# Matmuls of the ones tile into unread PSUM banks, during TensorE's waits in a two-layer graph network kernel

## The chip, the cores and the metric

The kernel runs on one core of a Trainium2 chip. The time is that of one execution on the device, in microseconds (us). A core has TensorE (matmuls, results to PSUM, 8 banks of 512 floats per partition), VectorE, ScalarE, GpSimd, and SyncE, which here issues the DMAs. Each engine runs its own instructions in order and waits for the others by semaphores.

## What is computed

Two layers of a graph network on 128 nodes with 768 features, each with a layernorm, a GAT convolution, an attention mix and a feed-forward stage:

```python
edge_index = jnp.stack([src, dst])
xn = _layernorm(x, axis=-1)
x = x + _L0_gnn_ref(xn, edge_index, ...) + _L0_mix_ref(xn[None], ...)[0]
x = x + _L0_ffn_ref(_layernorm(x, axis=-1)[None], ...)[0]
xn = _layernorm(x, axis=-1)
x = x + _L1_gnn_ref(xn, edge_index, ...) + _L1_mix_ref(xn[None], ...)[0]
x = x + _L1_ffn_ref(_layernorm(x, axis=-1)[None], ...)[0]
```

The first feed-forward stage is a mixture of 8 experts and a shared one; the second routes to 4 of 64 small networks in each of 8 groups and ends in a two-layer projection.

## The kernel before

The weights come as 122 chunks of at most 128 x 3072 floats, one DMA each, into a ring of 6 slots (`raw`). Each chunk is split in two: ScalarE rounds it to `whi` (L392), VectorE writes the rest to `wlo` (L661), both rings of 3 slots. TensorE makes three products of every pair of tiles, high by high, high by low, low by high (`part3`, L1059 to L1061). `up_chunk` multiplies the transposed activations by a chunk of 512 or 256 columns, `down` adds 384-column products into two banks. A chunk's DMA waits until VectorE is done with the chunk 6 before, ScalarE's rounding until TensorE is done with the chunk 3 before.

In order, TensorE runs: the six transposes of the first layernorm's result (`transpose6`, L1083); chunks 0 to 8 (queries, keys and values of the mix, first heads of the GAT), with small products and transposes for the mix between them; the first aggregation (L1155, L1157) and the two-column products `alphas` (L1166); a loop over the other heads (`step`); the tail chunks 27 to 31 and the second GAT convolution's single head (L1132, L1136, L1266); layernorm 2; 27 steps of three chunks for the experts (`fstep`); layernorm 3; the second layer's chunks 113 to 121 with its GAT and attention; layernorm 4; the routing (L1384 and on); 32 units of the last stage; the final projection.

A layernorm is VectorE's: the residual is added out of PSUM (L840), statistics, a power on GpSimd, then xn (L674). TensorE transposes xn, ScalarE copies the result out and rounds it, VectorE makes the low part `xTl` (L678), and only then the next chunk can start (`x_split`). VectorE's other work stands in its queue in the order in which it is written: low parts of chunks, softmaxes, residuals.

The order of every engine's instructions is written out by hand. `ones` is a 128 x 128 tile of floats made by GpSimd at the start, the last of the six `consts` events follows it.

Of the kernel before, what the change touches and what calls it, by code (L numbers as in the profile page):

```python
# [16 lines left out]
P = 128  # L17
# [20 lines left out]
BF16 = mybir.dt.bfloat16  # L38
# [42 lines left out]
def build(nc, x_d, src_d, dst_d, stream_d, small_d, wqb_d, wk_d, a2b_d, ga_d, brow_d, fw_d, w1b_d, g2_d, out_d):  # L81
    with ExitStack() as ctx:
        def sb(name, shape, dt=F32):
            return ctx.enter_context(nc.sbuf_tensor(name, shape, dt))
# [4 lines left out]
        ps = ctx.enter_context(nc.psum_tensor("ps", [P, 8, 512], F32))  # L89
# [13 lines left out]
        ones = sb("ones", [P, P])  # L103
# [157 lines left out]
        def wait(eng, s, v):  # L261

            if not (isinstance(v, int) and v <= 0):
                eng.wait_ge(s, v)
# [786 lines left out]
        def _(pe):  # L1051
            mm = nc.tensor.matmul

            def ready(c):
                pe.wait_ge(lo_ready, c + 1)
# [14 lines left out]
            def down(banks, k, off, ts, sh, sl, first=False, last=False):  # L1070

                for i, t in enumerate(ts):
                    for half in range(2):
                        a = off + i * D + half * HALF
                        ins = part3(ps[:, banks[half], 0:HALF], sh[:, t * P:(t + 1) * P], sl[:, t * P:(t + 1) * P],
                                    whi[:, k % S, a:a + HALF], wlo[:, k % S, a:a + HALF],
                                    first and i == 0, last and i == len(ts) - 1)
                return ins

            def transpose6(src, n):  # L1080
                pe.wait_ge(xn_ready, n)
                for b in range(KD):
                    ins = nc.tensor.transpose(ps[:, 2 + b // 3, (b % 3) * P:(b % 3 + 1) * P], src[:, b * P:(b + 1) * P], ident[:])  # L1083
                ins.then_inc(xT_out, 1)

            def x_split(n):
                pe.wait_ge(xTh_ready, n)
                pe.wait_ge(xTl_ready, n)

            def bias(banks, row, n, first=False, last=False):  # L1090
                pe.wait_ge(brow_in, 48)
                for half in range(2):
                    ins = mm(ps[:, banks[half], 0:HALF], ones[row:row + n, :], brow[row:row + n, half * HALF:(half + 1) * HALF],
                             start=first, stop=last)
                return ins

            pe.wait_ge(consts, 6)
            transpose6(xn, 1)


            def up_chunk(c, k, n, bank):
                ready(c)
                up(ps[:, bank, 0:n], k, n, xTh, xTl).then_inc(used, 1)

            def to_rows(v):

                pe.wait_ge(mix_dve, v)
                nc.tensor.transpose(ps[0:12, 5, 128:256], mixa, ident[:]).then_inc(mix_pe, 1)
# [5 lines left out]
            def weigh(v, t):  # L1114

                pe.wait_ge(mix_act, v)
                for half in range(2):
                    ins = mm(ps[0:12, 5 + half, 0:HALF], mixa, t[:, half * HALF:(half + 1) * HALF], start=True, stop=True)
                ins.then_inc(mix_pe, 1)

            def spread(v):

                pe.wait_ge(mix_dve, v)
                for half in range(2):
                    ins = mm(ps[:, 5 + half, 0:HALF], ones[0:12, :], gqm[0:12, half * HALF:(half + 1) * HALF],
                             start=True, stop=True)
                ins.then_inc(mix_pe, 1)

            def src_spread(h, n):

                pe.wait_ge(diag_ready, n)
                mm(ps[:, 4, P:2 * P], ones[:], dg, start=True, stop=True).then_inc(E_out, 1)  # L1132

            def A_transpose(n):
                pe.wait_ge(A_ready, n)
                nc.tensor.transpose(ps[:, 4, P:2 * P], zt1, ident[:]).then_inc(AT_out, 1)  # L1136

            def h_transpose(h, d):

                pe.wait_ge(h_copied, 2 * h + 2)  # L1140
                wait(pe, hT_copied, 2 * h)
                for b in range(4):
                    nc.tensor.transpose(ps[:, 7, b * P:(b + 1) * P], hsb[:, d, b * P:(b + 1) * P], ident[:])  # L1143
                wait(pe, AT_copied, h)
                for b in range(4, 6):
                    ins = nc.tensor.transpose(ps[:, 4, (b - 2) * P:(b - 1) * P], hsb[:, d, b * P:(b + 1) * P], ident[:])
                ins.then_inc(hT_out, 1)

            def aggregate(h, d):

                pe.wait_ge(AT_copied, h + 1)
                wait(pe, y_ready, h)
                for b in range(KD):
                    out = ps[:, 2 + b // 3, (b % 3) * P:(b % 3 + 1) * P]
                    mm(out, hsb[:, d, b * P:(b + 1) * P], ATs, start=True, stop=False)  # L1155
                    r = pick[:, 6 * h + b:6 * h + b + 1] if isinstance(h, int) else pick[:, bass.ds(h * 6 + b, 1)]
                    ins = mm(out, b1s[:], r.broadcast_to([112, P]), start=False, stop=True)  # L1157
                ins.then_inc(agg_out, 1)

            def alphas(h):  # L1160

                pe.wait_ge(hT_copied, 2 * h + 2)
                for b in range(KD):
                    a = (small[:, 12 * h + 2 * b:12 * h + 2 * b + 2] if isinstance(h, int)
                         else small[:, bass.ds(h * 12 + 2 * b, 2)])
                    ins = mm(ps[:, 4, 0:2], hTs[:, b * P:(b + 1) * P], a, start=b == 0, stop=b == KD - 1)  # L1166
                ins.then_inc(al_out, 1)

            def zero_start(banks):

                for b in banks:
                    mm(ps[:, b, 0:HALF], brow[96:97, 0:P], brow[96:97, 0:HALF], start=True, stop=False)
# [19 lines left out]
            up_chunk(6, 6, 256, 1)  # L1192
            pe.wait_ge(qkv_copied, 5)
            pe.wait_ge(small_in, 16)
            h_transpose(0, 0)
            to_rows(5)
            alphas(0)
            up_chunk(7, 7, 512, 0)
            to_columns(7)
            src_spread(0, 1)  # L1200
            up_chunk(8, 8, 256, 1)
            weigh(4, qkv[:, D:2 * D])
            A_transpose(1)
            h_transpose(1, 1)
            spread(8)
            pe.wait_ge(b1_ready, 1)
            aggregate(0, 0)
            alphas(1)
# [49 lines left out]
            ready(31)  # L1258
            down((5, 6), 31, 0, (4, 5), oTh, oTl, last=True).then_inc(used, 1)
            bias((0, 1), 0, 2)  # L1260
            src_spread(8, 9)
            A_transpose(9)
            pe.wait_ge(AT_copied, 9)
            pe.wait_ge(g_copied, 1)
            for half in range(2):
# [2 lines left out]


            zero_start((5, 6))  # L1270
            transpose6(xn, 2)
            x_split(2)
            def T(j, d):

                pe.wait_ge(hh_ready, j + 1)
                wait(pe, hTl_ready, j)
                for b in range(4):
                    ins = nc.tensor.transpose(ps[:, 4, b * P:(b + 1) * P], hhb[d][:, b * P:(b + 1) * P], ident[:])  # L1278
                ins.then_inc(T_out, 1)
# [3 lines left out]
            for i in range(2 * KD):  # L1283
                t, x = i // 2, (xTh, xTl)[i % 2]
                ins = mm(ps[:, 7, 0:8], x[:, t, :].bitcast(F32), small[:, a0 + 8 * t:a0 + 8 * t + 8],
                         start=i == 0, stop=i == 2 * KD - 1)
# [18 lines left out]
            down((5, 6), L1 - 1, 0, (0, 1, 2, 3), oTh, oTl, last=True).then_inc(used, 1)  # L1305


            transpose6(xn, 3)
            x_split(3)
            up_chunk(L1, L1, 256, 5)  # L1310
            up_chunk(L1 + 1, L1 + 1, 512, 0)

            def l1(s, v):
                pe.wait_ge(s, v)
# [34 lines left out]
            tr6(qkv[:, 2 * D:3 * D], 0)  # L1349
            l1(l1_act, 12)  # L1350
            bias((2, 3), 32, 2, first=True)
            l1(A_ready, 11)
            nc.tensor.transpose(ps[:, 6, 0:P], L1Z[:, 0:P], ident[:]).then_inc(l1_pe, 1)
            l1(l1_act, 14)
# [4 lines left out]
            for b in range(2):  # L1359
                for t in range(2):  # L1360
                    ins = mm(ps[:, 7, 256 + b * P:256 + (b + 1) * P], wsm[:, 512 + 256 * t + b * P:512 + 256 * t + (b + 1) * P],
                             gT[:, t * P:(t + 1) * P], start=t == 0, stop=t == 1)
            ins.then_inc(l1_pe, 1)
            l1(l1_dve, 3)
            ready(L1 + 6)
            down((2, 3), L1 + 6, 0, (0, 1, 2), xhf, xlf).then_inc(used, 1)
# [7 lines left out]
            ins.then_inc(F_out, 1)  # L1374


            transpose6(xn, 4)
            pe.wait_ge(f_act, 1)
            pe.wait_ge(fw_in, 16)

            for g in range(2):
                for t in range(KD):
                    a = (2 * t + g) * P
                    ins = mm(ps[:, 6, g * P:(g + 1) * P], fw("P")[:, a:a + P], hTs[:, t * P:(t + 1) * P],  # L1384
                             start=t == 0, stop=t == KD - 1)
            ins.then_inc(f_pe, 1)
            pe.wait_ge(f_act, 2)
            for g in range(2):
                ins = mm(ps[:, 4, 256 * g:256 * g + 256], zT[:, g * P:(g + 1) * P], fw("C")[:, 256 * g:256 * g + 256],
                         start=True, stop=True)  # L1390
# [34 lines left out]
            for g in range(2):  # L1425
                mm(ps[:, 6 + g, 0:P], brow[96:97, 0:P], brow[96:97, 0:P], start=True, stop=False, skip_group_check=True)
            for g in range(2):
                pe.wait_ge(f_dve, 2 + g)
                for s in range(4):
                    at = 512 * g + s * P  # L1430
                    ins = nc.tensor.transpose(ps[:, 4 + g, s * P:(s + 1) * P], wcat[:, at:at + P], ident[:])
                ins.then_inc(f_pe, 1)
# [146 lines left out]
```

## Time and profile before

| | |
|---|---|
| runs | 719.69, 723.71, 724.28 us (median 723.71) |
| span of the profiled execution, first to last instruction | 721.8 us; its own time is not listed apart from the three |
| mean granted TensorE clock | 0.948 |
| TensorE busy | 659.3 us (91%), 3486 matmuls |
| VectorE busy | 554.1 us (77%) |
| ScalarE busy | 445.1 us (62%) |
| GpSimd busy | 15.7 us (2%) |

Matmuls are pipelined: a matmul's row lasts longer than the distance to the next one's start, which is the time that it takes in a row of its kind. The granted clock is the share of full speed that the profile's record shows; 1.00 stands for 2.4 GHz and 0.50 for 1.2 GHz. Idle time in a row is that of the engine just before it, with the instruction that ended it.

### The profile page before, as it was taken

The page shows a single profiled execution, that of the slowest core. Times are in us where ns is not written, and L with a number is a line of the kernel's source. Part 1 is how long each engine was busy: PE and PEld are TensorE (multiplying, and loading weights), DVE is VectorE, ACT ScalarE, POOL GpSimd, SP SyncE. Part 2 cuts the span into 40 slices and gives each one's busy share as a digit, 9 for nine tenths or more (in the row PEclk, how much of TensorE's full clock was granted, in tenths as well). Part 3 has the DMA queues.
Part 4 walks back from the last instruction along what each step waited for, and adds up shares of the span by engine and source line. Part 5 has one row for each costly group of instructions (what it writes and reads, how often), then busy time and mean ns, then how long its engine had stood idle before and what let it go on. Part 6 is the DMA issues. An engine that isn't in the chain of part 4 may idle for free.

```text
span 721.8 us, 9349 instructions
## 1 busy us (share of the span) xinstructions
PE 659.3 (91%) x3486; PEld 548.5 (76%) x3486; DVE 554.1 (77%) x477; ACT 445.1 (62%) x366; POOL 15.7 (2%) x21
## 2 busy tenths in 40 slices
PE   1899999999878999999999999999999959675997
PEld 1667799999855888888888888888888857464443
DVE  6775577886667888888889888888888859747553
ACT  4564577775633767777676777766777736644242
POOL 2000000000000000000000000000000000320000
PEclk9997799999995999999999999999999989778899
DMA  8996366776373699999999999999999933730000
GB/s 337 389 393 245 134 261 262 272 312 238 137 262 137 262 379 358 362 354 362 373 358 370 364 364 353 368 373 358 361 364 373 342 136 139 294 117 1 1 1 23
DMA packets 19636, 196.49 MB, mean 272 GB/s; under 512 B 2449, under 2 KB 2577, under 8 KB 4514
## 3 DMA queue, kind: packets, MB, share of 16 engines
q1 hardware_dynamic: 19618, 196.25, 70.9%
q8 instruction: 12, 0.20, 0.1%
q14 instruction: 6, 0.05, 0.0%
HBM read 195.84 MB, written 0.39 MB: 272 GB/s over the span
## 4 chain that ended last, share of the span: by engine, by line
PE 80%; DVE 10%; ACT 5%; issue 3%; POOL 1%; DMA 0%; POOLq 0%; ACTq 0%; DVEq 0%
PE ps L1059 21%; PE ps L1060 20%; PE ps L1061 20%; DVE wlo L661 3%; ACT whi L392 3%; PE ps L1155 2%; PE ps L1406 2%; PE ps L1278 2%; PE ps L1166 2%; PE ps L1415 1%; PE ps L1399 1%; PE ps L1400 1%; PE ps L1083 1%; PE ps L1384 1%; PE ps L1143 1%
## 5 line engine op out<-in xcount | busy, mean ns | idle before, releaser
L661 DVE TENSOR_TENSOR wlo<-raw,whi 128x3072 fp32r<-128x3072 f32 (+2 forms) x121 | 394.4, 3262 | 56.9 <-ACT whi L392 56.3
L392 ACT ACTIVATE whi<-raw 128x3072 fp32r<-128x3072 f32 (+2 forms) x121 | 327.5, 2708 | 64.7 <-PE ps L1061 61.0
L1059 PE MATMUL ps<-whi,xTh 128*128 128x512 f32 (+2 forms) x510 | 203.0, 398 | 16.6 <-DVE wlo L661 10.2
L1060 PE MATMUL ps<-wlo,xTh 128*128 128x512 f32 (+2 forms) x510 | 197.0, 386 | 0.0
L1061 PE MATMUL ps<-whi,xTl 128*128 128x512 f32 (+2 forms) x510 | 196.5, 385 | 0.0
L1059 PEld LDWEIGHTS ps<-whi,xTh 128*128 128x128 f32 x510 | 99.6, 195 | 38.4 <-issue 14.8
L1061 PEld LDWEIGHTS ps<-whi,xTl 128*128 128x128 f32 x510 | 99.3, 195 | 19.9
L1060 PEld LDWEIGHTS ps<-wlo,xTh 128*128 128x128 f32 x510 | 99.6, 195 | 16.9 <-issue 0.2
L1059 PE MATMUL ps<-whi,oTh 128*128 128x384 f32 x312 | 106.6, 342 | 3.2 <-DVE oTl L770 1.7
L1060 PE MATMUL ps<-wlo,oTh 128*128 128x384 f32 x312 | 105.4, 338 | 0.0
L1061 PE MATMUL ps<-whi,oTl 128*128 128x384 f32 x312 | 105.2, 337 | 0.0
L1059 PEld LDWEIGHTS ps<-whi,oTh 128*128 128x128 f32 x312 | 59.1, 189 | 5.0 <-issue 2.3
L1060 PEld LDWEIGHTS ps<-wlo,oTh 128*128 128x128 f32 x312 | 59.1, 189 | 1.1
L1061 PEld LDWEIGHTS ps<-whi,oTl 128*128 128x128 f32 x312 | 59.0, 189 | 0.0
L535 ACT ACTIVATE hsb<-ps 128x512 f32<-128x512 f32 x27 | 16.2, 599 | 36.6 <-PE ps L1061 36.6
L1042 DVE TENSOR_TENSOR raw<-raw,ps 128x512 f32<-128x512 f32 x32 | 22.0, 688 | 17.6 <-PE ps L1406 17.4
L637 ACT ACTIVATE raw<-ps 128x512 f32<-128x512 f32 x32 | 18.8, 599 | 25.2 <-PE ps L1415 25.2
L398 ACT ACTIVATE hsb<-ps 128x512 f32<-128x512 f32 (+2 forms) x18 | 9.4, 523 | 28.7 <-PE ps L1061 28.7
L886 DVE SCALAR_TENSOR_TENSOR gz<-hsb,stat,ps 128x512 f32<-128x512 f32 x27 | 20.0, 742 | 0.4 <-PE ps L1061 0.4
L878 DVE TENSOR_TENSOR oTl<-ps,oTh 128x512 fp32r<-128x512 f32 x27 | 18.5, 684 | 2.1 <-ACT oTh L398 2.1
L1083 PE MATMUL ps<-ident,xn 128*128 128x128 f32 x24 | 5.5, 392 | 15.8 <-DVE xn L674 15.8
L840 DVE TENSOR_TENSOR xres<-ps,xres 128x768 f32<-128x768 f32 x4 | 3.8, 958 | 18.8 <-PE ps L1372 8.8
(255 smaller groups left out, 524.3 us busy)
## 6 DMA issues: line engine op xcount, KB each, us to landing
raw<-stream_d SPq DMA_DIRECT2D x113, 1536.0 KB, 8.3
raw<-stream_d SPq DMA_DIRECT2D x6, 768.0 KB, 7.3
raw<-fw_d SPq DMA_DIRECT2D x1, 4418.0 KB, 13.5
raw<-stream_d SPq DMA_DIRECT2D x2, 1152.0 KB, 5.2
raw<-stream_d SPq DMA_DIRECT2D x1, 1280.0 KB, 5.6
raw<-w1b_d SPq DMA_DIRECT2D x1, 1024.0 KB, 5.1
raw<-w1b_d SPq DMA_DIRECT2D x2, 512.0 KB, 6.9
qkv<-g_d SPq DMA_DIRECT2D x1, 768.0 KB, 11.9
```

What stands on the lines that cost most here:

```text
L392: nc.scalar.activation(whi[:, k % S, 0:n], raw[:, k % R, 0:n], ACT.Copy).then_inc(hi_ready, 1)
L535: nc.scalar.activation(asb[d], ps[:, d, :], ACT.Silu).then_inc(silu_done, 1)
L637: nc.scalar.activation(hg[:, 512 * d:512 * d + 512], ps[:, d, :], ACT.Gelu_apprx_tanh).then_inc(gelu_done, 1)
L661: V.tensor_tensor(wlo[:, k % S, 0:n], raw[:, k % R, 0:n], whi[:, k % S, 0:n].bitcast(F32), ALU.subtract).then_inc(lo_ready, 1)
L878: V.tensor_tensor(oTl[:, 0:FB], ps[:, 4, :], oTh[:, 0:FB].bitcast(F32), ALU.subtract).then_inc(hTl_ready, 1)
L886: V.scalar_tensor_tensor(hhb[d], asb[d], cj, ps[:, 2 + d, :], ALU.mult, ALU.mult).then_inc(hh_ready, 1)
L1042: V.tensor_tensor(b, b, ps[:, 4 + d % 2, :], ALU.mult).then_inc(weighted, 1)
L1059: mm(out, sh, wh, start=first, stop=False, skip_group_check=shared)
L1060: mm(out, sh, wl, start=False, stop=False, skip_group_check=shared)
L1061: return mm(out, sl, wh, start=False, stop=last, skip_group_check=shared)
L1155: mm(out, hsb[:, d, b * P:(b + 1) * P], ATs, start=True, stop=False)
L1166: ins = mm(ps[:, 4, 0:2], hTs[:, b * P:(b + 1) * P], a, start=b == 0, stop=b == KD - 1)
```

## The change

A helper `keep_busy(n, bank)` issues n matmuls of 256 columns: both operands are the `ones` tile read as bfloat16, the result goes to the first 256 floats of a bank that nobody reads afterwards. It waits for nothing and signals nothing. 18 calls, 257 matmuls in all, each with a weight load of its own. Nothing is removed or moved; the other engines' instructions are the same.

```diff
+            ones16 = ones[:].bitcast(BF16)
+            def keep_busy(n, bank):
+                for _ in range(n):
+                    mm(ps[:, bank, 0:256], ones16[:, 0:P], ones16[:, 0:256], start=True, stop=True)
             pe.wait_ge(consts, 6)
+            keep_busy(8, 7)
             transpose6(xn, 1)
+            keep_busy(32, 7)
...
             pe.wait_ge(small_in, 16)
+            keep_busy(5, 2)
             h_transpose(0, 0)
             to_rows(5)
+            keep_busy(8, 2)
             alphas(0)
             up_chunk(7, 7, 512, 0)
...
             weigh(4, qkv[:, D:2 * D])
+            keep_busy(6, 2)
             A_transpose(1)
             h_transpose(1, 1)
             spread(8)
+            keep_busy(6, 2)
             pe.wait_ge(b1_ready, 1)
             aggregate(0, 0)
             alphas(1)
...
             bias((0, 1), 0, 2)
+            keep_busy(8, 7)
             src_spread(8, 9)
+            keep_busy(10, 7)
             A_transpose(9)
+            keep_busy(2, 7)
             pe.wait_ge(AT_copied, 9)
...
             zero_start((5, 6))
+            keep_busy(14, 7)
             transpose6(xn, 2)
+            keep_busy(14, 7)
             x_split(2)
...
+            keep_busy(24, 7)
             transpose6(xn, 3)
+            keep_busy(14, 7)
             x_split(3)
             up_chunk(L1, L1, 256, 5)
...
             bias((2, 3), 32, 2, first=True)
+            keep_busy(24, 4)
             l1(A_ready, 11)
...
+            keep_busy(16, 4)
             l1(l1_dve, 3)
             ready(L1 + 6)
...
+            keep_busy(28, 0)
             transpose6(xn, 4)
+            keep_busy(6, 0)
             pe.wait_ge(f_act, 1)
...
             for g in range(2):
+                if g == 0:
+                    keep_busy(32, 5)
                 pe.wait_ge(f_dve, 2 + g)
```

On TensorE, around layernorm 2, these rows stood one behind the other before (the bias, the second GAT convolution's source scores, its transposed weights, its product, the zeroing of two banks, the transposes of xn):

```order
L1093 MATMUL ps<-brow,ones 128x384 x2
L1132 MATMUL ps<-gz,ones 128x128
L1136 MATMUL ps<-ident,gz 128x128
L1266 MATMUL ps<-hsb,gz 128x384 x2
L1172 MATMUL ps<-brow 128x384 x2
L1083 MATMUL ps<-ident,xn 128x128 x6
```

In the changed kernel, where L1102 is the helper and the lines behind it have moved on by 8 to 15:

```order
L1093 MATMUL ps<-brow,ones 128x384 x2
L1102 MATMUL ps<-ones 128x256 x8
L1140 MATMUL ps<-gz,ones 128x128
L1102 MATMUL ps<-ones 128x256 x10
L1144 MATMUL ps<-ident,gz 128x128
L1102 MATMUL ps<-ones 128x256 x2
L1281 MATMUL ps<-hsb,gz 128x384 x2
L1180 MATMUL ps<-brow 128x384 x2
L1102 MATMUL ps<-ones 128x256 x14
L1083 MATMUL ps<-ident,xn 128x128 x6
L1102 MATMUL ps<-ones 128x256 x14
L1059 MATMUL ps<-whi,xTh 128x512
```

Each wait of this stretch now has a group ahead of it, and the order of the rest is the same.

## Rows read from the trace of the kernel before

**Rows 1.** The page: granted TensorE clock in 40 slices (9 is full speed); chain shares.

```profile
PEclk9997799999995999999999999999999989778899
...
PE 80%; DVE 10%; ACT 5%; issue 3%; POOL 1%; DMA 0%; POOLq 0%; ACTq 0%; DVEq 0%
```

**Rows 2.** Timeline, TensorE, chunk 0: start, us, engine, line, tiles, idle before.

```profile
15.96 0.76 PE L1059 MATMUL ps<-whi,xTh 128*128 128x512 f32 x1 [7.45 <-DVE wlo L661]
16.52 0.63 PE L1060 MATMUL ps<-wlo,xTh 128*128 128x512 f32 x1
...
19.08 0.63 PE L1060 MATMUL ps<-wlo,xTh 128*128 128x512 f32 x1
...
19.86 0.39 PE L1059 MATMUL ps<-whi,xTh 128*128 128x512 f32 x1
...
21.72 0.39 PE L1061 MATMUL ps<-whi,xTl 128*128 128x512 f32 x1
```

**Rows 3.** Timeline, TensorE: 256-column matmuls of chunks 6 and 113.

```profile
48.49 0.28 PE L1061 MATMUL ps<-whi,xTl 128*128 128x256 f32 x1
...
49.85 0.28 PE L1061 MATMUL ps<-whi,xTl 128*128 128x256 f32 x1
...
592.03 0.41 PE L1061 MATMUL ps<-whi,xTl 128*128 128x256 f32 x1
...
595.24 0.41 PE L1061 MATMUL ps<-whi,xTl 128*128 128x256 f32 x1
```

**Rows 4.** Stretches: us, busy (x count) by engine, PEclk, DMA share, GB/s.

```profile
53.95:57.25 3.30, 3.30 (x9) 2.63 (x9) 2.25 (x3) 1.47 (x1) 0.00 (x0) 0.50 1.01 432
67.80:81.10 13.30, 13.30 (x43) 10.43 (x43) 7.17 (x7) 5.01 (x4) 0.00 (x0) 0.50 0.33 119
214.30:231.30 17.00, 11.90 (x25) 6.96 (x26) 12.59 (x16) 6.79 (x5) 0.55 (x1) 0.50 0.25 93
589.90:596.60 6.70, 5.13 (x21) 4.96 (x22) 6.19 (x3) 1.40 (x3) 0.00 (x0) 0.50 0.16 26
624.00:640.90 16.90, 9.57 (x30) 7.54 (x29) 12.82 (x19) 4.67 (x8) 4.18 (x2) 0.50 0.27 101
651.25:658.00 6.75, 5.61 (x25) 5.21 (x26) 4.84 (x4) 0.81 (x1) 0.00 (x0) 0.50 0.01 2
668.30:675.00 6.70, 5.61 (x31) 3.15 (x32) 4.34 (x9) 0.00 (x0) 0.00 (x0) 0.50 0.00 0
```

**Rows 5.** Timeline: first aggregation's transpose; chunk 32, the product and chunk 32 of layernorm 2.

```profile
64.40 0.33 PE L1136 MATMUL ps<-ident,gz 128*128 128x128 f32 x1 [0.46 <-DVE gz L760]
...
215.93 3.35 DVE L661 TENSOR_TENSOR wlo<-raw,whi 128x3072 fp32r<-128x3072 f32 x1
...
216.91 2.93 PE L1266 MATMUL ps<-hsb,gz 128*128 128x384 f32 x4 [0.37 <-ACT gz L398]
...
227.20 0.77 PE L1059 MATMUL ps<-whi,xTh 128*128 128x512 f32 x1 [1.94 <-issue]
```

**Rows 6.** Timeline behind layernorm 3: transposes, VectorE's two low parts, the scores' product.

```profile
588.66 0.87 PE L1083 MATMUL ps<-ident,xn 128*128 128x128 f32 x6 [3.89 <-DVE xn L674]
...
591.29 6.62 DVE L661 TENSOR_TENSOR wlo<-raw,whi 128x3072 fp32r<-128x3072 f32 x2
...
600.57 1.13 PE L1322 MATMUL ps<-gz,ones 128*128 128x512 f32 x2 [0.24 <-DVE gz L920]
```

**Rows 7.** Timeline, TensorE: the first projection matmul after the attention.

```profile
636.40 0.69 PE L1059 MATMUL ps<-whi,xTh 128*128 128x384 f32 x1 [2.44 <-DVE xTl L987]
```

**Rows 8.** Timeline, TensorE, layernorm 4: transposes and the 24 projections.

```profile
651.49 1.54 PE L1083 MATMUL ps<-ident,xn 128*128 128x128 f32 x6 [3.89 <-DVE xn L674]
653.94 4.88 PE L1384 MATMUL ps<-hTs,raw 128*128 128x128 f32 x24 [0.90 <-ACT hTs L398]
```

**Rows 9.** Timeline, TensorE, last stage: routing transposes, first projection of the units.

```profile
669.37 1.97 PE L1431 MATMUL ps<-ident,raw 128*128 128x128 f32 x8 [4.98 <-DVE raw L1032]
...
674.99 0.44 PE L1415 MATMUL ps<-raw 128*16 128x128 f32 x8
```

## The prediction

> **What bounds the kernel now.** I read the chain of waits first: 80% of the span lies on TensorE, 10% on VectorE [rows 1]. So the time is TensorE's own work plus the places where it waits. The row of the granted clock is next: it is not 9 everywhere, and it sags where the stages meet [rows 1]. The table by stretch shows it closer: seven stretches stand at 0.50, the lower level, 1.2 GHz [rows 4]. Before each of them TensorE did little: it waited for a layernorm or a softmax, or ran small transposes and two-column products. An eighth lies at the very start, where the record still says full speed and the matmuls do not: the first chunk's begin .43 us apart (2.56 us for six spacings from 16.52) and from 19.86 on .23 apart (1.86 us for eight) [rows 2]. So a 512-column matmul costs .427 us at 1.2 GHz and .2325 at 2.4 GHz, a 256-column one .214 (3.21 us for fifteen) and .113 (1.36 us for twelve) [rows 3].
>
> The change can only return what is slow in those stretches and also sets the end. The long middle, the 27 steps of the expert stage, stands at 9 throughout [rows 1] and is left alone.
>
> **Price of the fillers.** 257 matmuls of 256 columns are added, in 18 groups. The trace has no bfloat16 matmul of this width; the nearest row is the 256-column one, so I take .113 us each at the upper level and .214 at the lower: 29 or 55 us in all. None of it costs anything while it fits into a wait. No wait is added: each group stands ahead of a wait that TensorE has anyway, and what is queued behind a group is the next real matmul or transpose, with ScalarE's or VectorE's copy behind that.
>
> **Place by place**, gain of a held clock, then whether the group fits.
>
> *Start* (8 and 32). 32 take 6.8 us at the lower level; from the end of the transposes at 8.5 to the first matmul of chunk 0 there are 7.45 (the first row), so they fit at either level [rows 2]. The chunk runs from 15.96 to about 21.95 (21.72 and a spacing); 18 spacings of .2325 are 4.2 us, 1.8 less. VectorE and ScalarE wait for it next, so the gain travels. **-1.7**.
>
> *Before chunk 7* (5 and 8, at 50 to 52.5 us). The stretch 53.95 to 57.25 is 3.3 us of matmuls at 0.50 [rows 4]; at double speed half returns. **-1.5**.
>
> *First aggregation* (6 and 6, 63.9 to 67). Here TensorE hardly waits: .46 us ahead of the transpose at 64.40 [rows 5], and the aggregate follows the spread ahead of it with no wait at all. Twelve fillers are 1.36 us, so .9 us is added to the path. Behind it lie 13.3 us at 0.50 [rows 4], half of which, 6.6 us, could return. But after the second six come 12 two-column products and four one-row matmuls, of the sort that ran when the clock fell before, with no filler among them. Between +.9 and -5.7 I take the end nearer to the rows of before, as these still stand: **-1.0**.
>
> *End of the step loop*, near 184 us: the clock sags for a moment there too, and no filler is put there. **0**.
>
> *Layernorm 2* (8, 10, 2, 14, 14, at 211 to 227). 17 us at 0.50 hold 11.9 us of TensorE [rows 4], but half of that is not the gain. The product at 216.91 shortens by 1.5 us of its 2.93, yet VectorE subtracts chunk 32 until 219.28 (215.93 and 3.35) before it may add the residual, so only .55 of it travels [rows 5]. The six transposes cost 1.54 us at the lower and .87 at the upper level [rows 6, 8]: .67. The first expert chunk, 4.1 us at 0.50 from 227.20 [rows 4, 5], at .2325 for .427 gives 1.85. **-3.0**. The groups fit at the upper level.
>
> *Layernorm 3* (24 and 14, at 585 to 591). TensorE waits 3.89 us there [rows 6], 24 take 2.7. The chunk after it would gain 1.8 us. But VectorE has two low parts in its queue (6.62 us from 591.29) and then the attention scores, and TensorE's product at 600.57 waits for those, so it starts as before [rows 6]. What is late next is VectorE. **0** (to -2.6).
>
> *Second GAT layer* (24 and 16, at 625 to 636). VectorE sets the start at 636.40, where TensorE waited 2.44 us for the low part of the attention [rows 7]; only the 4.5 us of matmuls from there to 640.9 at 0.50 [rows 4] gain: **-2.0**.
>
> *Layernorm 4* (28 and 6). 28 take 3.2 of a wait of 3.89. Transposes .67; the 24 projections took 4.88 us, most at 0.50 [rows 4, 8]; at .11 each, the pace of a 128-column transpose in the .87 us of six, they take 2.8: 2.0. **-2.65**.
>
> *Routing of the last stage* (32). 3.6 us into a wait of 4.98 [rows 9]. From 669.37 to the first projection at 674.99 TensorE is busy all but for short waits on two VectorE copies; of 5.6 us at half speed I give back **-2.0** (bound 2.8).
>
> The sum is 13.85 us. The low stretches between the split groups (the first aggregation, layernorm 2, the second GAT layer) still hold 1 to 2 us without a filler, so I count one place of some 2 us as lost: 11.8 us. The span is 721.8; the three runs shown have 719.69, 724.28 and 723.71, so it stands 1.9 below their median, less than their spread. 723.71 less 11.8 is 711.9; I say **712**.
>
> **A rule against it, weighed.** The record's mean clock of .948 over 721.8 us is 75 us at the lower level. The Trainium skill, "TensorE: Matmul & The Clock Gate", section "Terms", prices throttled time as that time times (1 - K/N), here 75 x .5 = 37 us. By that rule the sum would be 37, by the rows 14: in layernorm 2 TensorE was busy 11.9 of 17 us, and behind layernorm 3 the gain ends at VectorE. The rows decide, the rule is a rival below.
>
> **The rivals.**
> 1. *The clock falls between the split groups.* In favour: in the second GAT layer it stood at 0.50 from 624 [rows 4], before the 24 fillers there can start; the five groups of layernorm 2 leave waits between them. Then chunk 7, layernorm 2, the second GAT layer and the aggregation give nothing (1.5 + 3.0 + 2.0 + 1.9 less): about 5.5 us of gain, 718.
> 2. *Slower: the fillers do not raise the clock and overrun their waits.* Filling costs .214 each then. Wait against cost: 28 in 3.89 overrun by 2.1, 24 in 3.89 by 1.2, 32 in 4.98 by 1.9, 16 in 2.44 by 1.0 [rows 2, 6 to 9]; the groups of layernorm 2 by some 3, the four groups before 67 us by 3.4, the rest by some 3: 15 us, 739. It decides from the point where more than half of the groups run at .214. Against: behind layernorm 3 the clock stood at 0.50 from 589.9 to 596.6, and TensorE ran little but 256-column matmuls from 592 until it rose [rows 3, 4].
> 3. *The whole of the half-speed time comes back* (the skill's rule): 686. In no stretch was TensorE the only bound; 2 in 100.
> 4. *VectorE takes over more*: as at 600.57, so also in layernorm 2 and in the last stage, whose terms then fall away: 11.8 less 5.0 leaves 6.8, 717; with layernorm 4 lost too, 719.6. In favour, the residual of layernorm 2 that waits for the low part [rows 5].
>
> **How the numbers follow.** One per cent, about what a measurement of this kernel can tell from no change, is 7.2 us: faster is below 716.5, slower above 731. Forecast, most places hold: .56, 707 to 716. Everything holds, the aggregation too (-5 and more): .09, near 706. Rivals 1 and 4: .25, 716 to 721, a quarter of it below 716.5. Rival 2: .08, a part of the groups being enough for 724 to 739. Rival 3: .02. Faster is .56 + .09 + .02 and .05 of rivals 1 and 4, .72; slower .06 of rival 2; same .22. The range 705 to 721 leaves out rivals 2 and 3, and the best of the full case: some .18.
>
> **What would show it.** Right: spacings of .23 from the first chunk on; 1.00 in the stretches of layernorms 2 and 4 and of the routing; the projections in about 2.8 us; residuals that come earlier by some 3 us after the aggregation, 6 at the expert stage, 8 at layernorm 4; TensorE's product behind layernorm 3 still waiting for VectorE. Wrong: fillers .2 us apart, transposes that start after xn is ready, 0.50 in the middle of a split wait, or a gain behind layernorm 3.

## The result, and the profile after

| | before | changed |
|---|---|---|
| median (lowest to highest) | 721.70 us (718.77 to 724.28), 4 runs | 710.38 us (707.45 to 712.55), 4 runs |
| ratio, 95% interval | | 0.9847 [0.981, 0.9883] |
| span of the profiled execution | 721.8 us | 710.8 us |
| mean granted TensorE clock | 0.948 | 0.982 |

The changed kernel is 11.3 us faster, and the whole interval lies beyond the 1% that a measurement here can tell from no change. 712.0 was predicted, with 705 to 721 as the range. Both kernels were profiled once more, each on a chip and in a comparison of its own: spans of 718.2 (clock 0.955) and 704.6 us (0.993), 13.6 us apart. I use both pairs below, since they differ in an instructive way. The change's profiled execution was the slowest of its four in the first pair (712.55 us) and the fastest of its five in the second (706.42 us), so a usual gain lies between the two: where the change was measured again, the medians were 719.78 and 708.05 us, 11.7 apart.

The page of the changed kernel: busy time of TensorE and VectorE, the granted clock in 40 slices, the shares of the chain that ended last, and the fillers' own group (busy time, mean ns of one, idle time before it).

```profile
PE 672.4 (95%) x3743; PEld 559.1 (79%) x3743; DVE 553.8 (78%) x477; ACT 445.1 (63%) x366; POOL 15.7 (2%) x21
...
PEclk9899999999999999999999999999999999899998
...
PE 79%; DVE 9%; ACT 6%; DMA 2%; issue 2%; SPq 0%; POOL 0%; ACTq 0%; DVEq 0%
...
L1102 PE MATMUL ps<-ones 128*128 128x256 bf16 x257 | 35.2, 295 | 4.3 <-POOL eb L353 4.3
```

The sags of [rows 1] (slices 4, 5, 13, 33 and 35 to 38) have gone but for an 8 in slice 35; 8s in slices 2 and 40 are new. TensorE is busier, 95% for 91%, with the fillers in it, and VectorE's time is what it was. The chain still lies four fifths on TensorE, as before: the same work goes faster, no other engine became the bound.

The same by stretch, in the columns of [rows 4]: duration; busy time and count of TensorE, its weight loads, VectorE, ScalarE, GpSimd; granted clock; DMA share; GB/s.

```profile
16.80:23.60 6.80, 6.07 (x14) 4.78 (x15) 3.95 (x2) 4.24 (x2) 0.00 (x0) 0.50 1.02 424
...
74.80:78.20 3.40, 3.40 (x9) 2.66 (x9) 2.06 (x4) 2.16 (x1) 0.00 (x0) 0.50 0.07 22
180.60:184.00 3.40, 3.01 (x9) 3.04 (x10) 2.79 (x9) 1.59 (x2) 0.00 (x0) 0.50 0.02 5
207.00:225.00 18.00, 13.70 (x79) 9.01 (x79) 13.35 (x21) 7.48 (x6) 0.55 (x1) 1.00 0.36 136
583.00:590.00 7.00, 5.73 (x42) 4.86 (x40) 5.89 (x3) 3.25 (x3) 0.00 (x0) 1.00 0.15 21
617.50:624.40 6.90, 6.90 (x28) 4.01 (x26) 6.26 (x9) 2.41 (x2) 4.39 (x2) 0.51 0.55 232
...
642.00:652.00 10.00, 6.90 (x46) 5.63 (x46) 8.70 (x18) 5.48 (x9) 0.17 (x1) 1.00 0.01 2
661.00:670.00 9.00, 9.00 (x93) 4.47 (x92) 4.96 (x8) 3.59 (x6) 0.00 (x0) 1.00 0.01 2
702.90:706.30 3.40, 3.40 (x7) 1.84 (x6) 0.00 (x0) 0.00 (x0) 0.00 (x0) 0.50 0.00 0
```

Layernorm 2 (207 to 225), layernorm 3, layernorm 4 and the routing stand at 1.00, where [rows 4] had 0.50. Five stretches at 0.50 remain: behind the start, in chunk 9 behind the aggregation's two-column products, at the end of the step loop, under the second GAT layer's 24 fillers, and, new, in the last product of the program.

What this did to single instructions, in the timeline of the changed kernel (start, us, engine, line, tiles, idle before):

```profile
8.33 4.46 PE L1102 MATMUL ps<-ones 128*128 128x256 bf16 x32
...
17.54 0.76 PE L1059 MATMUL ps<-whi,xTh 128*128 128x512 f32 x1 [4.75 <-DVE wlo L661]
18.10 0.63 PE L1060 MATMUL ps<-wlo,xTh 128*128 128x512 f32 x1
...
219.99 0.88 PE L1083 MATMUL ps<-ident,xn 128*128 128x128 f32 x6 [1.59 <-DVE xn L674]
...
582.36 0.88 PE L1083 MATMUL ps<-ident,xn 128*128 128x128 f32 x6 [1.25 <-DVE xn L674]
...
594.27 1.12 PE L1341 MATMUL ps<-gz,ones 128*128 128x512 f32 x2 [1.42 <-DVE gz L920]
...
619.01 5.30 PE L1102 MATMUL ps<-ones 128*128 128x256 bf16 x24
624.10 0.40 PE L1373 MATMUL ps<-ident,gz 128*128 128x128 f32 x1
...
629.96 0.44 PE L1059 MATMUL ps<-whi,xTh 128*128 128x384 f32 x1 [0.76 <-DVE xTl L987]
...
658.52 1.32 PE L1456 MATMUL ps<-ident,raw 128*128 128x128 f32 x8 [1.35 <-DVE raw L1032]
...
702.48 4.54 PE L1483 MATMUL ps<-qkv,yb 128*128 128x384 f32 x8
```

The transposes still wait for xn, 1.59 us at layernorm 2 and 1.25 at layernorm 3, where [rows 6] had 3.89: the groups fitted into their waits. At layernorm 2 the six now take .88 us; before they took 1.54 there, as at layernorm 4 [rows 8]. Behind layernorm 3 the scores' product waits 1.42 for VectorE, .24 before [rows 6]: what TensorE gained there became waiting. The waits table of the changed kernel (engine, tile, line, what for: us in total, times, longest) says the same of all layernorms at once, and of the routing's transposes, which waited 4.98 in [rows 9]:

```profile
PE ps L1083 <- DVE xn L674: 4.4, 4, 1.6
...
PE ps L1341 <- DVE gz L920: 1.4, 1, 1.4
PE ps L1456 <- DVE raw L1032: 1.4, 1, 1.4
```

Differences of starts between two such rows, taken in both kernels, cut the program into stages. Stage by stage (change less before, us):

| stage, from start to start | predicted | first pair | second pair |
|---|---|---|---|
| program start to chunk 0 | 0 | +1.58 | +0.56 |
| chunk 0 | -1.7 | +1.03 | -1.50 |
| chunk 7 and first aggregation, to the loop's first transposes | -2.5 | -5.72 | -2.54 |
| step loop, its end, product of layernorm 2 | -0.55 | -0.60 | -0.67 |
| transposes and first chunk of layernorm 2 | -2.5 | -2.57 | -2.79 |
| expert stage, layernorm 3, to the second GAT's bias | 0 | 0 | 0 |
| second GAT layer | -2.0 | -2.26 | -2.34 |
| layernorm 4, to the first hidden product | -2.65 | -2.29 | -2.42 |
| routing and units | -2.0 | -1.89 | -1.93 |
| final projection | 0 | +1.69 | 0 |
| sum | -13.9 | -11.0 | -13.6 |

Six stages repeat in both pairs to .22 us. The first three and the last don't, and that is where the experiments went.

### The profile page after: what moved, and what is told of

It is laid out like the page before. It is cut to its first block, busy times and chain, and to the rows that moved or that the text cites. A ratio compares the mean times of both kernels' runs of the same rounds, so it can differ in the third digit from the quotient of the medians.

```text
span 710.8 us, 9862 instructions
## 1 busy us (share of the span) xinstructions
PE 672.4 (95%) x3743; PEld 559.1 (79%) x3743; DVE 553.8 (78%) x477; ACT 445.1 (63%) x366; POOL 15.7 (2%) x21
## 4 chain that ended last, share of the span: by engine, by line
PE 79%; DVE 9%; ACT 6%; DMA 2%; issue 2%; SPq 0%; POOL 0%; ACTq 0%; DVEq 0%
PE ps L1059 21%; PE ps L1060 20%; PE ps L1061 20%; DVE wlo L661 4%; ACT whi L392 3%; PE ps L1429 2%; PE ps L1163 2%; PE ps L1295 2%; PE ps L1438 1%; PE ps L1174 1%; PE ps L1102 1%; DMA raw<-stream_d 1%; DMA raw<-w1b_d 1%; PE ps L1422 1%; PE ps L1423 1%
## 5 line engine op out<-in xcount | busy, mean ns | idle before, releaser
L1059 PE MATMUL ps<-whi,xTh 128*128 128x512 f32 (+2 forms) x510 | 199.5, 391 | 10.0 <-DVE wlo L661 8.3
L1060 PE MATMUL ps<-wlo,xTh 128*128 128x512 f32 (+2 forms) x510 | 193.8, 380 | 0.0
L1061 PE MATMUL ps<-whi,xTl 128*128 128x512 f32 (+2 forms) x510 | 193.8, 380 | 0.0
L1059 PEld LDWEIGHTS ps<-whi,xTh 128*128 128x128 f32 x510 | 96.9, 190 | 31.1 <-issue 8.3
L1061 PEld LDWEIGHTS ps<-whi,xTl 128*128 128x128 f32 x510 | 96.7, 190 | 19.5
L1060 PEld LDWEIGHTS ps<-wlo,xTh 128*128 128x128 f32 x510 | 97.0, 190 | 16.7 <-issue 0.2
L1102 PE MATMUL ps<-ones 128*128 128x256 bf16 x257 | 35.2, 295 | 4.3 <-POOL eb L353 4.3
L1102 PEld LDWEIGHTS ps<-ones 128*128 128x128 bf16 x257 | 26.5, 106 | 12.8 <-POOL eb L353 4.3
## 6 DMA issues: line engine op xcount, KB each, us to landing
raw<-fw_d SPq DMA_DIRECT2D x1, 4418.0 KB, 13.3
qkv<-g_d SPq DMA_DIRECT2D x1, 768.0 KB, 11.7
```

Of the source, the lines that this page charges most:

```text
L1059: mm(out, sh, wh, start=first, stop=False, skip_group_check=shared)
L1060: mm(out, sh, wl, start=False, stop=False, skip_group_check=shared)
L1061: return mm(out, sl, wh, start=False, stop=last, skip_group_check=shared)
L1102: mm(ps[:, bank, 0:256], ones16[:, 0:P], ones16[:, 0:256], start=True, stop=True)
```

## The experiments

All are edits of the changed kernel; they add or drop fillers and leave out nothing of the computation. Ratios are to the kernel before on the same chip, in the same comparison; profiles are of one execution each. The groups of layernorm 4 and of the routing were not taken out alone: what they return rests on the stages above.

**The aggregation's groups.** Do the 6 and 6 at the first aggregation earn anything?

```diff
             weigh(4, qkv[:, D:2 * D])
-            keep_busy(6, 2)
             A_transpose(1)
...
             spread(8)
-            keep_busy(6, 2)
             pe.wait_ge(b1_ready, 1)
```

> Leaves out the 6 and 6 fillers around the first aggregation. Theory, after the trace of the changed kernel: they hold the clock through the aggregation, so without them the stretch from the first aggregation to chunk 9's end is at 0.50 again and the kernel is 3 to 4 us slower than the changed one, some 714 us. Rival, the prediction's own term: they return 1.0 us only, so 711 to 712 us. Second rival: they cost .9 us and the clock holds without them, 709 to 710 us.

Measured: 708.73 us (706.31 to 711.01), .985 [.9827, .9873], the same as the change, and not the 3 to 4 us slower of my theory. From head 0's two-column products to head 1's the profile counts 14.97 us where the change has 15.61, and from there to the residual of layernorm 2 it is the same as in the change's second profile to .02. So the 12 fillers add .64 us, somewhat under the .9 I had priced, and give back nothing. Without them the aggregation and its products ran at full speed all the same. The stretches of this run, in the columns of [rows 4], the aggregation and then part of chunk 9:

```profile
62.00:68.50 6.50, 6.50 (x40) 4.84 (x40) 4.76 (x3) 2.67 (x5) 0.00 (x0) 1.00 0.38 127
68.60:72.10 3.50, 3.50 (x10) 2.69 (x10) 1.67 (x4) 3.11 (x2) 0.00 (x0) 0.51 0.60 249
```

**Chunk 7's groups.**

```diff
             pe.wait_ge(small_in, 16)
-            keep_busy(5, 2)
             h_transpose(0, 0)
             to_rows(5)
-            keep_busy(8, 2)
             alphas(0)
```

> Leaves out the 5 and 8 fillers ahead of chunk 7, keeps the 6 and 6 of the first aggregation. Theory: these thirteen carry the clock over both chunk 7 and the aggregation, so without them 17 to 18 us lie between the first and the second set of two-column products, as in the kernel before (17.85), and the kernel is 1.5 to 4 us slower. Rival: the clock of the aggregation depends on its own twelve, 16.5 us there, 1 us slower.

Measured: 712.93 us (710.21 to 714.06), .9893 [.9867, .9919], the highest ratio of the removals. The same stage takes 18.73 us, 3.1 more than in the change, and in it chunk 7 runs at the lower level, now for 6.9 us where the kernel before had 3.3 [rows 4]. The second row is the aggregation, with its 12 fillers, at full speed:

```profile
53.50:60.40 6.90, 6.90 (x20) 5.64 (x21) 3.81 (x3) 2.09 (x1) 0.00 (x0) 0.51 0.89 357
65.00:70.00 5.00, 5.00 (x32) 3.12 (x29) 4.66 (x6) 1.66 (x5) 0.00 (x0) 1.00 0.01 5
```

It is the 13 ahead of chunk 7 that pay, not the 12 at the aggregation.

**The kernel before, again.** All 18 calls and the helper are taken out.

```diff
-            def keep_busy(n, bank):
-                for _ in range(n):
-                    mm(ps[:, bank, 0:256], ones16[:, 0:P], ones16[:, 0:256], start=True, stop=True)
...
-            keep_busy(8, 7)
             transpose6(xn, 1)
-            keep_busy(32, 7)
```

> The kernel before once more, for a second profile. Theory: the places where the clock falls follow the waits, so stages take as in the first profile, within 0.3 us, but for those with the clock at the edge: chunk 0, the first aggregation, the step loop's end, the final projection (4.4 or 6.1 us). Rival: every place falls in every execution, and all stages agree within 0.1 us.

Measured: 720.05 us, span 718.2. Its stretches around the aggregation:

```profile
67.40:70.80 3.40, 3.40 (x19) 3.40 (x17) 2.09 (x2) 0.00 (x0) 0.00 (x0) 0.50 0.26 76
74.20:77.60 3.40, 3.40 (x9) 2.63 (x8) 1.86 (x4) 2.82 (x2) 0.00 (x0) 0.50 0.01 2
```

The first profile had one low stretch of 13.3 us here [rows 4]; this one has two of 3.4 with full speed between. From head 0's products to the loop the kernel before takes 34.97 us in the one profile and 31.80 in the other, the change 29.25 in both. So 3.2 of the 5.7 us that the first pair shows belong to that one execution of the kernel before. The loop's end and layernorm 2 differ too: from the loop's first transposes to the residual 132.40 against 131.41, a fall at 184 us that this profile lacks.

**The start.**

```diff
             pe.wait_ge(consts, 6)
-            keep_busy(8, 7)
             transpose6(xn, 1)
-            keep_busy(32, 7)
```

> Leaves out the 8 and 32 fillers at the start. Theory: in the changed kernel's profiled execution they returned nothing, as they ended 4.7 us before chunk 0 was ready and the clock fell again, so without them the time is the same within 0.5 us, and chunk 0's spacings are again .43 us for the first nine or ten. Rival, the prediction's term: without them 1.7 us slower. Second rival: they delay the first loads (chunk 0 began 1.6 us later in the changed kernel's trace), so without them chunk 0 begins at 16.0 again and the kernel is 1.6 us faster.

Measured: 709.76 us (708.16 to 710.75), .985 [.9828, .9872], the ratio of the change: in the median its 40 fillers at the start return nothing that can be told. Chunk 0 takes 5.99 us, as it did before, and the change's own first profile was worse still, 7.02. Beside it the same kernel as the change, run again without any edit:

> The changed kernel once more, beside the others. Theory: 709 to 711 us; stages as in its first profile but for chunk 0 (4.3 to 7.0 us, by how long it is waited for) and the last stretch (4.4 to 8.4 us). Rival: the first profile's losses there are its rule, chunk 0 7.0 and the last stretch 6.1 again.

Measured: 708.05 us (706.42 to 711.03), .9848 [.9826, .987], a little under the 709 to 711 us expected; chunk 0 in 4.28 us. Its timeline, against the rows from 8.33 on above:

```profile
8.35 5.71 PE L1102 MATMUL ps<-ones 128*128 128x256 bf16 x32
...
16.86 0.47 PE L1059 MATMUL ps<-whi,xTh 128*128 128x512 f32 x1 [2.80 <-DVE wlo L661]
```

In the first profile the same 32 fillers came to their faster pace earlier and were over in 4.46 us instead of 5.71, and chunk 0 came later, since its DMA landed later: ScalarE waited 1.85 us for it and began to round at 11.24, against 10.56 here and 9.48 before. Both made the hole behind the fillers longer, 4.75 us for 2.80, and in the longer one the clock fell. That the length of the hole alone decides is not shown, though. In the profile without chunk 7's groups the same 32 fillers were slower still and the hole was shorter, and yet the clock fell in it, at 16.0 us:

```profile
8.16 5.81 PE L1102 MATMUL ps<-ones 128*128 128x256 bf16 x32
...
16.52 0.77 PE L1059 MATMUL ps<-whi,xTh 128*128 128x512 f32 x1 [2.55 <-DVE wlo L661]
```

Eight of the profiles taken here have the 32 at the start. In three of them chunk 0 took 4.28 us (holes of 2.67 to 2.80), in four 5.59 to 5.82 (2.55 to 3.89), in one 7.02 (4.75); in the three without fillers there, 5.78 to 5.99. So the 32 returned their gain in three executions of eight. A longer group leaves less of a hole:

```diff
             transpose6(xn, 1)
-            keep_busy(32, 7)
+            keep_busy(52, 7)
```

> 52 fillers in place of the 32 after the first transposes. Theory: they end at 15 to 16 us, 1 to 2.5 us before chunk 0 is ready, the clock holds, chunk 0's spacings are .23 from the first on: 1.7 to 2.6 us faster than the changed kernel where that lost the clock, 708 to 709 us. Rival: the fillers overrun and chunk 0 begins later by up to 2 us: 710 to 712 us.

Measured: 707.67 us (704.83 to 710.81), .9807 [.9785, .9829]. In its profile 52 fillers take 6.30 us, the wait behind them is 2.26, and chunk 0 takes 4.28, the same to .01 as in the two other profiles below with 52 or more fillers there. Yet the span is 709.0, the longest of its five, as its last stretch shows in the timeline:

```profile
8.05 6.30 PE L1102 MATMUL ps<-ones 128*128 128x256 bf16 x52
...
16.61 0.47 PE L1059 MATMUL ps<-whi,xTh 128*128 128x512 f32 x1 [2.26 <-DVE wlo L661]
...
696.95 2.92 PE L1093 MATMUL ps<-brow,ones 1*128 1x384 f32 x4
699.80 5.49 PE L1483 MATMUL ps<-qkv,yb 128*128 128x384 f32 x8
```

From the final bias to the last residual it took 8.38 us, the first profile of the change 6.06, the second and both of before 4.37. No filler stands near, and the instructions are the same in all.

**Fillers at two edges.** An edge is here a place where the clock falls in some executions and holds in others: the end of the step loop and the last four units.

```diff
+            keep_busy(4, 7)
             src_spread(7, 8)
+            keep_busy(4, 7)
             ready(27)
...
                     spread_weights(u + 2)
+                if u + 4 >= UNITS:
+                    keep_busy((2, 2, 4, 4)[u - UNITS + 4], 0)
```

> The changed kernel with two more places: 4 and 4 fillers at the end of the step loop (ahead of the source scores and of chunk 27), and 2, 2, 4, 4 among the last four units of the last stage. Theory: the last stretch, final projection included, runs at 0.50 in most executions of the changed kernel, 1.7 to 4 us; filled, it takes 4.4 us from the bias to the residual, and the step loop's end no longer falls: 1.5 to 2.5 us faster than the changed kernel, some 708.5 us. Rival: the added fillers sit on the path there (VectorE's weighing alternates with TensorE) and cost what they return, 710 us.

Measured: 707.2 us (706.03 to 709.87), .983 [.9805, .9855]. Neither fall is in its profile:

```profile
174.00:187.00 13.00, 12.79 (x88) 11.76 (x87) 7.98 (x14) 7.67 (x7) 0.00 (x0) 1.00 0.37 139
688.00:700.00 12.00, 12.00 (x98) 6.27 (x97) 4.12 (x6) 3.12 (x7) 0.00 (x0) 1.00 0.01 1
```

The 12 in the last units cost .27 us (projections to final bias 40.22 for 39.95), the last stretch takes 4.37, and the span is 704.7 us. The second profile of the change has 704.6 without these fillers, as no fall met it at these two places. But that was its fastest execution. Of the ten profiles of the change and its edits without fillers in the last units, eight lose 1.6 to 4.0 us in the last stretch (6.01 to 8.38 us for 4.37); neither profile of the kernel before does, and neither of the two with these fillers. So the change brings a loss there in most executions, and the 12 seem to insure against it. Two profiles do not prove that, and interval and median do not set this kernel apart from the change.

**Layernorm 3.**

```diff
-            keep_busy(24, 7)
             transpose6(xn, 3)
-            keep_busy(14, 7)
             x_split(3)
```

> Leaves out the 24 and 14 fillers around layernorm 3. Theory: VectorE sets the scores' product behind it, so the granted clock falls there again (0.50 for some 7 us), but that product starts the same time after layernorm 3's residual as with them, 15.8 us, and the time stays as in the changed kernel, within 0.5 us. Rival: the chunks there are on the path, 1.8 to 2.6 us slower.

Measured: 710.77 us (709.95 to 711.92), .9871 [.9851, .9891]. From the transposes to the scores' product it is 11.91 us, as in the kernel before, the change and every other run, although the clock stood at 0.50 here from 580.2 to 587.0. Two rows of its timeline say why:

```profile
581.54 6.62 DVE L661 TENSOR_TENSOR wlo<-raw,whi 128x3072 fp32r<-128x3072 f32 x2
...
590.83 1.12 PE L1339 MATMUL ps<-gz,ones 128*128 128x512 f32 x2 [0.17 <-DVE gz L920]
```

VectorE's two low parts last 6.62 us as in [rows 6], and even at the lower level TensorE stands .17 us before VectorE's scores. These 38 fillers can go; the last kernel below leaves them out as well. This kernel's median lies 2.7 us above the change's second, on another chip; by the ratios it is 1.7, and the intervals overlap. Its profile shows the difference elsewhere: with a span of 707.9, chunk 0 took 5.81 us and the last stretch 6.06, 3.2 together over the second profile of the change.

**Layernorm 2.**

```diff
-            keep_busy(8, 7)
             src_spread(8, 9)
-            keep_busy(10, 7)
             A_transpose(9)
-            keep_busy(2, 7)
...
-            keep_busy(14, 7)
             transpose6(xn, 2)
-            keep_busy(14, 7)
             x_split(2)
```

> Leaves out the five groups of layernorm 2 (48 fillers). Theory: its stages go back to those of the kernel before: transposes to chunk 32 3.48 us (2.81 with them), chunk 32 to the router 6.2 to 6.4 (4.27), and .5 more up to the residual, 3.1 us in all. Rival: the 14 after the transposes do most of it alone and the others nothing; not told apart by this run, which bounds only their sum.

Measured: 712.23 us in one run. The low stretch is back, as long as in [rows 4]:

```profile
207.30:224.40 17.10, 11.60 (x24) 6.72 (x25) 12.66 (x17) 6.79 (x5) 0.55 (x1) 0.50 0.26 93
```

Against the change's second profile the product costs .68 (131.42 for 130.74), the transposes .67 (3.48 for 2.81), the first chunk 1.73 (6.00 for 4.27): 3.1 us, where the prediction's three terms were .55, .67 and 1.85. Which of the five groups does it, no run tells.

**The 24 of the second GAT layer.** They ran at the lower level, 5.30 us, and ended 1.3 us too late for the transpose behind them.

```diff
             bias((2, 3), 32, 2, first=True)
-            keep_busy(24, 4)
             l1(A_ready, 11)
```

> Leaves out the 24 fillers of the second GAT layer, keeps the 16. Theory: the clock, which falls ahead of them anyway, then stays at 0.50 into the projection: from the bias to the projection still 13.15 to 13.3 us, as VectorE sets it, but the projection to the residual 10 to 11.2 us in place of 9.13, 1 to 2 us slower. Rival: the 16 suffice, 9.13.

Measured: 711.86 us in one run. From the bias to the first projection it takes 13.92 us, the change 13.14, from there to the residual 9.34 for 9.13: the 24 are worth 1.0 us. I had put more on it, 10 to 11.2 us for the second of the two. How it loses, in its timeline:

```profile
621.49 0.48 PE L1372 MATMUL ps<-ident,gz 128*128 128x128 f32 x1 [3.79 <-DVE gz L968]
...
626.13 3.62 PE L1102 MATMUL ps<-ones 128*128 128x256 bf16 x16
629.41 0.65 PE L1059 MATMUL ps<-whi,xTh 128*128 128x384 f32 x1
```

The 3.79 us wait is unfilled, so the 16 behind it run at the lower level, .2 us each, and overrun: the projection follows them without a wait, where in the change it waits .76 for VectorE. By 629.9 us, half a microsecond into the projection, the clock is back at 1.00, and so most of the 2 us stays. The change pays the same kind of overrun one group earlier, where .76 of slack stands behind it.

**Every group doubled**, for the price of fillers that don't fit:

```diff
-                for _ in range(n):
+                for _ in range(2 * n):
```

> Every group twice as long, 514 fillers. Theory: the clock holds as before and only what reaches beyond a wait is paid, at .113 us a filler: chunk 7 and the aggregation 2.9 us, layernorm 2 1.3, layernorm 3 1.4 (the second group there stays hidden behind VectorE), the second GAT layer 2 to 3, layernorm 4 2.4, the routing 2.3, the start up to 1.4: 12 to 14 us slower than the changed kernel, 722 to 724 us, no faster than before. Rival: the sizes are far from the edge, some 3 us slower, 713 us.

Measured: 720.65 us (716.3 to 723.76), 1.0009 [.9987, 1.0031]: 12.6 us more than the change in the same comparison, and all of the gain is gone. Its timeline at layernorms 2 and 4 and at the routing:

```profile
218.24 0.87 PE L1083 MATMUL ps<-ident,xn 128*128 128x128 f32 x6
...
643.77 6.28 PE L1102 MATMUL ps<-ones 128*128 128x256 bf16 x56
649.88 0.82 PE L1083 MATMUL ps<-ident,xn 128*128 128x128 f32 x6
...
660.21 7.16 PE L1102 MATMUL ps<-ones 128*128 128x256 bf16 x64
667.21 1.04 PE L1456 MATMUL ps<-ident,raw 128*128 128x128 f32 x8
```

No transpose waits for xn any more; each starts where the fillers end, at .11 us a filler. The 56 delay layernorm 4 by 2.1 us, the 64 the routing by 1.8, the 48 and 32 the second GAT layer by 3.4. Nor do more fillers end the falls: five stretches at 0.50 remain, four of them where the change has them.

**What pays, together**: 52 at the start, none at the aggregation and at layernorm 3, and the two edges filled.

```diff
-            keep_busy(32, 7)
+            keep_busy(52, 7)
...
-            keep_busy(6, 2)
             A_transpose(1)
             h_transpose(1, 1)
             spread(8)
-            keep_busy(6, 2)
...
+            keep_busy(4, 7)
             src_spread(7, 8)
+            keep_busy(4, 7)
...
-            keep_busy(24, 7)
             transpose6(xn, 3)
-            keep_busy(14, 7)
...
+                if u + 4 >= UNITS:
+                    keep_busy((2, 2, 4, 4)[u - UNITS + 4], 0)
```

> All together: 52 fillers at the start, none around the first aggregation or layernorm 3, the step loop's end and the last units filled, the rest as in the changed kernel. Theory: 1 to 1.7 us from the start, .6 from the aggregation, 1 from the loop's end, 1.7 from the tail, nothing from layernorm 3: 4 to 5 us faster than the changed kernel, 705 to 706 us. Rival: the places trade with each other, no better than 707.7 us, the 52 fillers alone.

Measured: 707.7 us (706.77 to 710.09), .9837 [.9814, .9861], span 705.0. It is not the 4 to 5 us faster that I expected. I had added up the losses of the change's first profile, the slowest of four executions; by the ratios (.9837 for .9848) 0.8 us of it came, less than the intervals can tell. No kernel here is shown to beat the change; the .9807 of the longer start comes nearest, its interval ending where that of the change begins (.9829 and .9826).

## Why the prediction came out

The time was right and so was the mechanism. Three of the steps behind it missed, and the time came out as well as it did in part by luck, as their errors cancel. In the first pair the residuals after the aggregation, at the end of the expert stage and ahead of layernorm 4 come 3.7, 6.3 and 8.6 us earlier, where some 3, 6 and 8 were named; but the first of these rests on the errors below.

*Price of the fillers*: right. 52 in 6.30 us, 56 in 6.28 and 64 in 7.16 are .11 to .12 each at full speed, 24 in 5.30 are .22 at the lower level, the two values taken from the 256-column rows [rows 3].

*Chunk 7 and the aggregation*: the sum of -2.5 is the second pair's -2.54, but its split failed. "Between +.9 and -5.7 I take the end nearer to the rows of before ... -1.0" priced the aggregation's 12 fillers as a gain; they cost .64 and give nothing. Chunk 7's -1.5 came from the 3.3 us at 0.50 in one profile; its 13 fillers are worth 3.1 in the one profile without them. Two errors of opposite sign, and the 13.3 us at 0.50 on which the -5.7 rested were not there in the second profile of before.

*Start*: missed in five profiles of eight. "They fit at either level" was true, and it was the wrong question: what counts is whether the clock holds through the hole left behind. Where it held, chunk 0 gained 1.50 to 1.7; in four profiles it came out .4 us or less from the kernel before, and in the first pair it lost 1.03. Chunk 0's later DMA is another 1.58 of the first pair. Whether the fillers cause it stays open: chunk 0 begins between 15.75 and 17.54 us with them, and between 15.96 and 16.30 without.

*Layernorm 2*: -3.0, measured -3.1 by removal, each of its three terms within .13. *Layernorm 3*: 0, by removal 0.00. *Second GAT layer*: -2.0, measured -2.3. *Routing*: -2.0, -1.9 in both pairs.

*Layernorm 4*: -2.65, in the two pairs -2.3 and -2.4. The projections gained what was said (4.88 us to 2.94), and the transposes .66. But of the transposes' .66 only .35 arrived, as ScalarE was late. Part of the chain of waits of the changed kernel there (start, us, what):

```profile
633.25 7.21 DMA raw<-w1b_d
...
640.48 1.91 ACT whi L398
642.39 1.90 ACT wlo L398 x2
644.29 0.70 ACT hTs L398
...
645.04 2.96 PE ps L1407 x24
```

ScalarE rounds the weights of the last stage as soon as their DMA has landed, and only then copies the transposes out.

*The lost place*: I took 2 us off for one place that would fall between the split groups. Layernorm 2 and the second GAT layer gave their terms in full; the losses came elsewhere. In the first pair they are 2.7 against the start's term, 1.58 by the later DMA, and 1.69 in the final projection, which I had not named and where there is no filler. The 3.2 us too much around the aggregation set half of it off; with .1 from the other terms 2.9 stay, which is 13.9 less 11.0. In the second pair only the .56 of the DMA was lost, and its 13.6 comes near the full sum of 13.85. The medians, 11.3 and 11.7 us apart, are what the sum with its 2 us off says, but the profiles show that loss at the start and in the last stretch: the size was right, the place was not, and that is luck.

*The rivals.* The clock did fall between the split groups in one place, the second GAT layer, and its term came all the same, as .76 us of slack stood behind the overrun. Overrunning fillers (739) did not come: in both profiles of the change only the two groups at the start and the 24 of the second GAT layer ran, in whole or in part, at .21 us a filler, the other fifteen at .11. The doubled groups show the price of an overrun, 12.6 us. VectorE took over behind layernorm 3 alone. That all half-speed time comes back did not happen: between the second pair the clock went from .955 to .993, so by that record, which does not show the start's low level, 64.6 us at the lower level became 9.9, and 13.6 us of time were gained for these 54.7, a quarter. By the rule that the Trainium skill gives in "TensorE: Matmul & The Clock Gate", section "Terms", they would be worth 27; in this kernel TensorE waits through much of them.

## What to carry to other kernels

Fill a wait with matmuls of your own where the granted clock falls in or behind it and TensorE's work behind it is what the others wait for; work out the gain from that work alone, and look for the engine that is late next. Size the group at full speed, so that it does not overrun: twice the fillers cost all of the gain. Where the wait is long and the clock low to begin with, as at the start, fill more of it: 52 fillers held the clock in both profiles, 32 in three of eight. And take several profiles of both kernels, and look where each stands in the spread of its kernel's times, since a stretch that is slow in one may not be in the other.

## What the runs showed of the hardware that I had not expected

Whether the clock falls at an edge is not settled by the instructions there. The same instructions behind the final bias took 4.37, 6.06 and 8.38 us, chunk 0 behind the same 32 fillers from 4.28 to 7.02, and the end of the step loop some 1.05 us more or less, in kernels that don't differ there. The Trainium skill, "TensorE: Matmul & The Clock Gate", section "Part 1: The HAM clock gate", says that the window in which the gate watches the engine runs freely and does not start anew with a kernel, so that the same kernel meets it in another phase from run to run. These rows agree with it; they do not show the window itself. Nor is it chance alone: the last stretch fell in eight of ten profiles with the change, and in neither of the kernel before. What these places share is what TensorE did just before: it waited, or ran transposes, two-column products and other small matmuls with short waits between them.

A wait just before is not needed: in the kernel with every group doubled the clock fell at 229.9 us, behind 24 eight-column products that ran from 226.2 to 228.8 us with no wait among them; in the change the same products went by without a fall.

Neither the pace of the fillers nor the hole behind them tells by itself whether the clock falls: 32 in 4.46 us left a hole in which it fell and 32 in 4.91 us one in which it held, 32 in 5.71 us one in which it held and 32 in 5.81 us one in which it fell.
